# Sums of key and query inner products by TensorE identity products instead of VectorE reductions

## The chip, the cores and the metric

One core of a Trainium2 chip. The kernel is a single launch on that core; the metric is the device time of the launch in microseconds (us), median of several runs. Engines: PE (TensorE), DVE (VectorE), ACT (ScalarE), POOL (GpSimd), SP (which issues transfers).

## What is computed

A block of three residual layers on `x` of 8 x 512 x 128 (f32): half an expert layer, an attention-like recurrent layer, half an expert layer. The change lies in the middle one. Its core, cut down:

```python
q = q * rsqrt(sum(q * q, axis=-1) + 1e-12)      # 16 heads of 8 numbers
k = k * rsqrt(sum(k * k, axis=-1) + 1e-12)
def step(carry, x):                              # over 512 time steps
    vec, St = carry
    vec_new = u * rot(vec) + r * c
    pred  = einsum('bhij,bhi->bhj', St, k)
    delta = v - pred
    S_new = a * St + b * (k[..., :, None] * delta[..., None, :])
    read  = einsum('bhij,bhi->bhj', S_new, q)
    return (vec_new, S_new), (vec_new, read)
```

The reads and the `vec` states are normalised, multiplied by `W_out` and gated.

## The kernel before

**Tiling.** The 512 time steps are 4 blocks (`n`) of 128. Within a block the recurrence goes in 32 chunks of 4 steps (`NC` = 32, `CK` = 4). One partition holds one of the 8 x 16 = 128 pairs of batch and head. To take four steps at once, a chunk needs the inner products of its keys with its (scaled) keys one, two and three steps earlier, and of its queries with its keys zero to three steps earlier: per block 32 x (3 + 2 + 1) = 192 key products and 32 x (4 + 3 + 2 + 1) = 320 query products, each a sum over `HD` = 8 numbers.

**DVE**, `attention()`, per block: `recurrence(n)` (the 32 chunks, L1452 to L1476, which also sums read terms at L1434), then `between(n)`: it finishes the reads, prepares the keys of block n+1 (`key_norms`, `scale_keys`, `keys_to_start`, `keys_to_end`), forms the key products (`key_products`), scales the reads by their norms for PE (L1505, L1510), forms the query products (`query_products`), solves the small triangular systems (`solve`, L1412 and L1414), takes the layer's output `y` from PE (L1521) and adds it to `X` (L1525). Block 0 is prepared ahead of its recurrence by the same functions.

**The products.** `dots` multiplies elementwise (L1374: 3 multiplications for keys, 4 for queries) and sums over the 8 numbers with one reduction for each distance (L1379). Then each sum is scaled by a decay factor (L1389 keys, L1399 queries).

**PE**, in the order in which it is written: `stage(0)`, then for each n `stage(n+1)` and `project(n)`. A stage makes the projections of a block: L571, L592/L594, transposes L578, then the gate projection (two rounds of L613, a product with one row of ones, and L615), then sums of squares (L624, L626; stage 0 has L626 alone). The next stage starts with L452 and L571. `project(n)` ends with: squares of the reads L662, transposes of the reads L671, transposes of the scaled reads L681 (they wait for `mem_ready` from DVE's L1510), and two halves of `y`, each L689, L691 (again one row of ones) and L694.

**ACT** takes PE's results out of PSUM in order. Within block n it is queued: all evictions of stage n+1, ending with the gates (L926); then `keep_states(n, 0)` (L1037, L1038); then `addends(n, 2)` (L975). DVE's chunk 16 waits for that addend ahead of L1467. The evictions of stage n+1 are queued behind `addends(n, 1)`, which for n of 1 or more waits for `pre_done`, counted by DVE when `between(n-1)` has ended.

**POOL**: `rotation(n)`, some 76 us, then `read_terms(n)`, whose terms DVE sums from chunk 18 on.

Of the kernel before, what the change touches and what calls it, by code (L numbers as in the profile page):

```python
# [12 lines left out]
P = 128  # L13
B, S, D = 8, 512, 128
H, HD, KT = 16, 8, 4
E, I = 8, 512
CH = I // P
NB = S // P
# [21 lines left out]
CK = 4  # L40
NC = P // CK
PART = 8
PARTS = tuple(range(0, NC + 1, PART))
KEPT_CREDIT = 2
READS = CK * (len(PARTS) - 1)
SEG = 8
NG = P // SEG

# [72 lines left out]
def ring_of_project(n):  # L121

    return RING_ATT + STAGE_USES + n * BLOCK_USES + (STAGE_USES if n + 1 < NB else 0)
# [46 lines left out]
def macaron_kernel(nc, hidden, w_first, w_second, taps, tap_rows_in, bias_second, lane_consts, w_mem, w_vec, router_wt, gate_wt, up_wt, down_wt, out):  # L170
    ctx = ExitStack()
    with ctx:
# [3 lines left out]
        def sem(name):  # L176
            return ctx.enter_context(nc.semaphore(name))
# [18 lines left out]
        class Space:  # L196
# [47 lines left out]
        pred = during.take(2 * PART * CK * HD * (HD + 1)).rearrange("p (c t j i) -> p c t j i", t=CK, j=HD, i=HD + 1)  # L244
# [6 lines left out]
        score = terms_space[:, 0:10 * NC * HD]  # L251
        kk_raw = terms_space[:, 10 * NC * HD:10 * NC * HD + 3 * P].rearrange("p (d t) -> p d t", d=3)
        sq = score[:, 0:B * D].rearrange("p (b d) -> p b d", d=D)
        reads = post.take(HD * P).rearrange("p (t j) -> p t j", j=HD)

        late = Space(att.at)
# [62 lines left out]
        qk_raw = gate_up_ps[:, 3, 0:3 * P].rearrange("p (d t) -> p d t", d=3)  # L319
# [31 lines left out]
        att_free, ctrl_ready = sem("att_free"), sem("ctrl_ready")  # L351
        ang_reduced, sines_done, sincos_ready, qk_squared, q_ss_ready, k_std, pre_done = (
            sem(n) for n in ("ang_reduced", "sines_done", "sincos_ready", "qk_squared", "q_ss_ready", "k_std", "pre_done"))
        heads_in, k_squared, k_summed = sem("heads_in"), sem("k_squared"), sem("k_summed")
        halo_ready, pairs_used, vec_ready, vec_squared, chain_done = (
            sem(n) for n in ("halo_ready", "pairs_used", "vec_ready", "vec_squared", "chain_done"))
# [85 lines left out]
        def _(pe):  # L442
# [119 lines left out]
            def stage(n, U):  # L562
# [40 lines left out]
                for g in range(len(HEAD_ORDER)):  # L603
# [4 lines left out]
                    lane_group(u, [heads(r0 + r) for r in range(4)])  # L608
                    u += 1

                for half in range(2):
                    pe.wait_ge(turn_free, U + u + 1)
                    pe.matmul(bank(U + u), ones[0:1, :], over(lc[0:1, L_BOG:L_BOG + D], 1, 4), start=True, stop=False)  # L613
                    for k in range(4):
                        last = pe.matmul(bank(U + u)[:, k * D:(k + 1) * D], xnT[:, 4 * half + k, KT - 1:],  # L615
                                         first_w[:, PAIRS:], start=False, stop=(k == 3))
                    last.then_inc(turned, 1)
                    u += 1
# [10 lines left out]
                u += 1  # L629
                assert u == STAGE_USES  # L630

            def project(n, U):

                u = 0

# [31 lines left out]
                for half in range(2):  # L667
# [5 lines left out]
                    last.then_inc(turned, 1)  # L673
                    u += 1

                pe.wait_ge(mem_ready, 2 * (n + 1))
                for half in range(2):
                    pe.wait_ge(turn_free, U + u + 1)
# [4 lines left out]
                    last.then_inc(turned, 1)  # L683
                    u += 1

                for half in range(2):
                    pe.wait_ge(yv_ready, 2 * n + half + 1)
                    pe.wait_ge(turn_free, U + u + 1)
                    pe.matmul(bank(U + u), ident, yv[:, 4 * half:4 * half + 4, :].rearrange("p b d -> p (b d)"),  # L689
                              start=True, stop=False)  # L690
                    pe.matmul(bank(U + u), ones[0:1, :], over(lc[0:1, L_BOUT:L_BOUT + D], 1, 4), start=False, stop=False)  # L691
                    pe.wait_ge(memT_ready, 2 * n + half + 1)
                    for k in range(4):
                        last = pe.matmul(bank(U + u)[:, k * D:(k + 1) * D], memT[:, 4 * half + k, :],  # L694
                                         mem_w[:, :], start=False, stop=(k == 3))
                    last.then_inc(turned, 1)
                    u += 1
                assert u == PROJECT_USES

            def attention():  # L700
                pe.wait_ge(weights_ready, 1)
                stage(0, RING_ATT)
                for n in range(NB):
                    if n + 1 < NB:
                        stage(n + 1, ring_of_stage(n + 1))
                    project(n, ring_of_project(n))

            pe.wait_ge(c_in, 32)
            pe.wait_ge(consts_ready, 1)
# [8 lines left out]
        def _(act):  # L718
# [107 lines left out]
            def stage(n, U, first=False):  # L826
# [91 lines left out]
                    u += 1  # L918
                if first:
                    query_squares()  # L920
                if n >= 2:

                    act.wait_ge(att_free, n)
# [116 lines left out]

            def attention():
                stage(0, RING_ATT, first=True)
                place_values(0)
                lane_norms(0, RING_ATT)
                for n in range(NB):
                    more = n + 1 < NB
                    if n:
                        act.wait_ge(pre_done, n + 1)
                        addends(n, 1)
                    if more:  # L1050
                        stage(n + 1, ring_of_stage(n + 1))
                    keep_states(n, 0)
                    addends(n, 2)
                    if more:
                        act.activation(qk_sq[:, 1], k_t, ACT.Square)
# [12 lines left out]
                    memory_out(n, ring_of_project(n), more)  # L1068
# [12 lines left out]
        def _(dve):  # L1081
# [281 lines left out]
                    dve.tensor_tensor(ke_c[:, :, r], kb_c[:, :, r], over(now[CK - 2 - r][:, :, CK - 1], 2, HD), ALU.mult)  # L1363
                link(dve.tensor_copy(ke_c[:, :, CK - 1], kb_c[:, :, CK - 1]))

            def dots(a, outs, d0):

                a_c, kb_c, at, made = by_step(a), by_step(kb), 0, []
                flat = "p c r i -> p c (r i)"
                for d in range(d0, CK):  # L1370
                    n_r = CK - d
                    buf = score[:, at:at + NC * n_r * HD].rearrange("p (c r i) -> p c r i", c=NC, i=HD)
# [3 lines left out]
                    made.append((buf, outs[d - d0][:, :, d:]))  # L1376
                link(last)
                for buf, out_d in made:
                    last = dve.tensor_reduce(out_d, buf, AX.X, ALU.add)  # L1379
                link(last)  # L1380

            def key_products(n):

                if n:
                    dve.wait_ge(states_kept, kept(n - 1, 4))
                raw = [by_step(kk_raw[:, d, :]) for d in range(3)]
                dots(k_t, raw, 1)
                for d in range(1, CK):
                    last = dve.tensor_tensor(by_step(kk[:, (d - 1) * P:d * P])[:, :, d:], raw[d - 1][:, :, d:],  # L1389
                                             by_step(rk[:, d - 1, :])[:, :, d:], ALU.mult)  # L1390
                link(last)

            def query_products(n):

                dve.wait_ge(qk_squared, n + 1)
                raw = [by_step(qk[:, 0, :])] + [by_step(qk_raw[:, d, :]) for d in range(3)]
                dots(q_t, raw, 0)
# [91 lines left out]
            def between(n, U, more=True):  # L1489
# [38 lines left out]
            def attention():  # L1528
# [284 lines left out]
```

## Time and profile before

| | us |
|---|---|
| median of 3 runs (1252.5 to 1253.54) | 1252.65 |
| profiled execution, its own time | 1251.19 |
| its span | 1248.9 |

| engine | busy us | share of span |
|---|---|---|
| PE | 845.1 | 68% |
| DVE | 860.2 | 69% |
| ACT | 474.2 | 38% |
| POOL | 702.5 | 56% |

The span has three parts: the first expert layer to about 333 us, the recurrent layer to about 935 us, the second expert layer after it. The profiled execution is 2.3 us longer than its span and 1.46 us shorter than the median. The clock of PE is shown as PEclk: 0.50 is 1.2 GHz, 1.00 is 2.4 GHz. An f32 matmul of the program appears as two MATMUL records (8 matmuls are x16), a transpose as one. A matmul's mean duration overlaps its neighbour's, so the pace of a run of them is read from its length divided by its count.

### The profile page before, as it was taken

What the parts mean: (1) busy time and instruction counts of PE and PEld (TensorE: products, weight loads), DVE (VectorE), ACT (ScalarE), POOL (GpSimd) and SP (SyncE); (2) the same over time, 40 slices, a digit from 0 to 9 for tenths busy, and PEclk for the clock granted to TensorE, in tenths of its full rate; (3) what the DMA queues carried; (4) which work ended last, traced back from release to release, by engine and by line L of the source; (5) the groups of instructions that cost most, each with busy time, mean ns of one, the idle gap of its engine ahead of it and who ended that gap; (6) DMA issues with size and microseconds to landing.
All of it is one profiled execution on the core that took longest, in us unless ns stands there. A gap on an engine that the chain in (4) does not pass through costs nothing.

```text
span 1248.9 us, 19360 instructions
## 1 busy us (share of the span) xinstructions
PE 845.1 (68%) x5246; PEld 702.9 (56%) x5247; DVE 860.2 (69%) x1906; ACT 474.2 (38%) x878; POOL 702.5 (56%) x943
## 2 busy tenths in 40 slices
PE   6279999992969860797428971502046579999980
PEld 6269999992435450444324451302036479999980
DVE  5765555555859789991999649997936855555545
ACT  3654444441474442245412353201115634444430
POOL 2037777651059755985569843998420057777740
PEclk9989999996969865696656956555565689999995
DMA  9201111114110000000000000000005111111117
GB/s 337 68 24 48 46 47 48 44 40 110 34 35 18 0 1 0 18 0 1 0 1 0 1 1 0 0 0 0 1 8 208 54 36 48 46 49 46 46 35 202
DMA packets 48599, 53.09 MB, mean 43 GB/s; under 512 B 5528, under 2 KB 42784, under 8 KB 47776
## 3 DMA queue, kind: packets, MB, share of 16 engines
q1 hardware_dynamic: 39328, 33.57, 8.4%
q0 software_dynamic: 9216, 18.89, 5.1%
q8 instruction: 21, 0.34, 0.1%
q14 instruction: 34, 0.28, 0.1%
HBM read 35.66 MB, written 16.78 MB: 42 GB/s over the span
## 4 chain that ended last, share of the span: by engine, by line
PE 54%; DVE 25%; ACT 7%; POOL 7%; issue 5%; DMA 2%; DVEq 0%; SPq 0%; ACTq 0%; POOLq 0%; PEldq 0%
PE gate_up_ps L532 21%; PE xt_eo_ps L542 10%; PE turn L592 7%; DVE arena L1434 4%; DVE arena L1470 3%; DVE gate_up_ps L1476 2%; PE turn L472 2%; PE turn L594 2%; PE turn L571 2%; DVE xt_eo_ps L1467 2%; DVE arena L1457 2%; PE turn L490 2%; ACT arena L914 1%; PE xt_eo_ps L519 1%; POOL arena L1652 1%
## 5 line engine op out<-in xcount | busy, mean ns | idle before, releaser
L532 PE MATMUL gate_up_ps<-arena 128*128 128x128 f32 x2304 | 285.6, 278 | 0.0
L532 PEld LDWEIGHTS gate_up_ps<-arena 128*128 128x128 f32 x2304 | 273.4, 195 | 0.0
L1602 POOL DMA_INDIRECT arena<-xn_dram,token_of x144 | 142.6, 990 | 187.1 <-DVE token_of L1204 142.3
L1611 POOL DMA_INDIRECT y_dram<-arena,dest_of x144 | 149.6, 1039 | 85.8 <-issue 51.6
L1719 POOL TENSOR_TENSOR arena<-states,arena 128x512 f32<-128x512 f32 x64 | 81.1, 1267 | 130.8 <-DVE arena L1434 70.9
L542 PE MATMUL xt_eo_ps<-arena 128*128 x1152 | 152.4, 275 | 1.2 <-DVE arena L1240 1.2
L798 ACT ACTIVATE arena<-gate_up_ps 128x512 f32<-128x512 f32 x144 | 86.0, 597 | 172.3 <-PE gate_up_ps L532 171.1
L1231 DVE TENSOR_TENSOR arena<-arena,gate_up_ps 128x512 f32<-128x512 f32 x144 | 99.0, 688 | 70.2 <-ACT arena L798 58.3
L542 PEld LDWEIGHTS xt_eo_ps<-arena 128*128 128x128 f32 x1152 | 140.2, 192 | 1.6 <-issue 1.6
L1246 DVE COPY arena<-arena 128x512 f32 x144 | 62.3, 432 | 86.6 <-issue 86.4
L804 ACT ACTIVATE arena<-arena 128x512 f32 x144 | 90.8, 631 | 59.2 <-PE gate_up_ps L532 57.8
L660 PE MATMUL turn<-q_ss,lc 128*128 128x128 f32 x8 | 3.2, 502 | 152.3 <-ACT arena L1006 152.3
L1467 DVE TENSOR_REDUCE xt_eo_ps<-arena 128x32 f32<-128x288 f32 x128 | 57.6, 450 | 63.2 <-ACT arena L975 63.2
L592 PE MATMUL turn<-second_w,xnT 128*128 128x384 f32 (+1 forms) x256 | 92.7, 505 | 1.3
L660 PEld LDWEIGHTS turn<-q_ss,lc 128*128 128x128 f32 x8 | 2.0, 313 | 153.9 <-ACT arena L1006 153.9
L1470 DVE TENSOR_TENSOR arena<-arena,xt_eo_ps 128x256 f32<-128x256 f32 x128 | 79.1, 618 | 4.4
L592 PEld LDWEIGHTS turn<-second_w,xnT 128*128 128x128 f32 x256 | 46.0, 189 | 39.5 <-issue 15.0
L1652 POOL TENSOR_TENSOR arena<-arena 128x384 f32<-128x384 f32 x56 | 65.1, 1184 | 2.2
L1476 DVE TENSOR_REDUCE gate_up_ps<-arena 128x64 f32<-128x320 f32 x128 | 63.3, 495 | 4.4
L1434 DVE TENSOR_REDUCE arena<-arena 128x64 f32<-128x576 f32 (+1 forms) x64 | 54.3, 852 | 15.2 <-POOL arena L1722 12.4
L1240 DVE COPY arena<-xt_eo_ps 128x128 f32<-128x128 f32 x144 | 42.0, 292 | 24.7 <-PE xt_eo_ps L542 11.2
L1457 DVE TENSOR_TENSOR arena<-arena,gate_up_ps 128x256 f32<-128x256 f32 x128 | 53.4, 417 | 4.0 <-DVE gate_up_ps L1476 0.5
(252 smaller groups left out, 1642.4 us busy)
## 6 DMA issues: line engine op xcount, KB each, us to landing
arena<-y_dram SPq DMA_DIRECT2D x16, 512.0 KB, 5.6
xn_dram<-arena SPq DMA_DIRECT2D x10, 512.0 KB, 3.2
arena<-gate_wt SPq DMA_DIRECT2D x2, 2048.0 KB, 9.2
arena<-up_wt SPq DMA_DIRECT2D x2, 2048.0 KB, 13.6
arena<-down_wt SPq DMA_DIRECT2D x2, 2048.0 KB, 18.2
arena<-xn_dram,token_of POOLq DMA_INDIRECT x144, 2.5
y_dram<-arena,dest_of POOLq DMA_INDIRECT x144, 2.3
X<-hidden SPq DMA_DIRECT2D x4, 512.0 KB, 6.5
```

Of the source, the lines that this page charges most:

```text
L532: last = pe.matmul(ps[:, k % 2, c * P:(c + 1) * P], weights[:, k % 2, c * P:(c + 1) * P], xsT[:, k % 2, :], start=True, stop=True)
L542: last = pe.matmul(eo_ps[:, 0:D], hid[:, k % 2, c * P:(c + 1) * P], down_w[:, ds(e, 1), c, :].rearrange("p a d -> p (a d)"), start=(c == 0 ...
L592: pe.matmul(out_ps[:, 0:cols], xnT[:, b, j:j + P], second_w[:, j, 0:cols], start=(j == KT - 1), stop=False)
L798: act.activation(silu[:, k % 2, :], gate_ps[:, k % 2, :], ACT.Silu).then_inc(silu_ready, 1)
L804: act.activation(gate_now[:, k % 2, :], gate_w[:, ds(e, 1), :].rearrange("p a i -> p (a i)"), ACT.Copy).then_inc(gate_now_ready, 1)
L1231: dve.tensor_tensor(hid[:, k % 2, :], silu[:, k % 2, :], up_ps[:, k % 2, :], ALU.mult).then_inc(h_ready, 1)
L1434: dve.tensor_reduce(by_step(reads)[:, cs, r, :], terms[:, k % 4, 0:cs.stop - cs.start, :, 0:HD + r + 1], AX.X, ALU.add).then_inc(terms_use ...
L1467: k = mark(dve.tensor_reduce(de.rearrange("p (t j) -> p t j", j=HD), pred[:, at], AX.X, ALU.add))
L1470: link(dve.tensor_tensor(outer[:, :, 0:CK].rearrange("p (j i) s -> p s j i", i=HD), over(ke_c[:, c], 2, HD), over(de.rearrange("p (t j) -> ...
L1476: link(dve.tensor_reduce(state_ps[:, (c + 1) % NC, :], outer[:, :, :], AX.X, ALU.add))
L1602: pool.indirect_dma_start(out=rows[:, k, :], out_offset=None, in_=xn_dram, in_offset=bass.IndirectOffsetOnAxis(ap=token_of[:, j:j + 1], ax ...
L1611: pool.indirect_dma_start(out=y_dram, out_offset=bass.IndirectOffsetOnAxis(ap=dest_of[:, j:j + 1], axis=0), in_=eo[:, j % STORES, :], in_o ...
```

## The change

The multiplications stay on DVE. The reductions (L1379) go. In their place PE runs, for keys and again for queries, 8 matmuls with the identity as stationary operand: the i-th takes number i of every product (moving operand, one f32 in 8) and accumulates into the same PSUM region, 192 columns for keys (`k_sums`), 320 for queries (`q_sums`). DVE then scales out of PSUM. New names: `add_key_dots` and `add_query_dots` on PE; `key_factors` and `query_factors` on DVE; semaphores `k_dotted`, `q_dotted` (DVE to PE) and `k_added`, `q_added` (PE to DVE).

```diff
+                if n == 0:
+                    add_key_dots(0)
+                    add_query_dots(0)
                 for half in range(2):
                     pe.wait_ge(turn_free, U + u + 1)
                     pe.matmul(bank(U + u), ones[0:1, :], over(lc[0:1, L_BOG:L_BOG + D], 1, 4), start=True, stop=False)
...
+            def add_dots(n, out, dots, dotted, added):
+
+                pe.wait_ge(dotted, n + 1)
+                if n:
+                    pe.wait_ge(states_kept, (len(PARTS) - 1) * n + KEPT_CREDIT)
+                terms = dots.rearrange("p (x i) -> p x i", i=HD)
+                for i in range(HD):
+                    last = pe.matmul(out, ident, terms[:, :, i], start=(i == 0), stop=(i == HD - 1))
+                last.then_inc(added, 1)
...
+                if more:
+                    add_key_dots(n + 1)
                 pe.wait_ge(mem_ready, 2 * (n + 1))
...
+                if more:
+                    add_query_dots(n + 1)
                 for half in range(2):
                     pe.wait_ge(yv_ready, 2 * n + half + 1)
...
                 if first:
                     query_squares()
+                    place_values(0)
...
-            def dots(a, outs, d0):
+            def dots(a, out, d0, done):
...
-                link(last)
-                for buf, out_d in made:
-                    last = dve.tensor_reduce(out_d, buf, AX.X, ALU.add)
-                link(last)
+                last.then_inc(done, 1)
...
+            def key_products(n):
+
+                dots(k_t, k_dots_later if n else k_dots_first, 1, k_dotted)
+                link(dve.tensor_copy(rk_kept, rk))
+
+            def key_factors(n):
+
+                dve.wait_ge(k_added, n + 1)
+                for d, raw in enumerate(summed(k_sums, 1), 1):
+                    last = dve.tensor_tensor(by_step(kk[:, (d - 1) * P:d * P])[:, :, d:], raw,
+                                             by_step(rk_kept[:, d - 1, :])[:, :, d:], ALU.mult)
                 link(last)
...
+            def query_factors(n):
+
+                dve.wait_ge(q_added, n + 1)
+                raw = summed(q_sums, 0)
+                dve.tensor_copy(by_step(qk[:, 0, :]), raw[0])
                 for d in range(1, CK):
-                    last = dve.tensor_tensor(by_step(qk[:, d, :])[:, :, d:], raw[d][:, :, d:],
+                    last = dve.tensor_tensor(by_step(qk[:, d, :])[:, :, d:], raw[d],
                                              by_step(decay[:, d - 1, 1:])[:, :, d:], ALU.mult)
...
                     key_products(n + 1)
+                    query_products(n + 1)
...
                 if more:
-                    query_products(n + 1)
+                    key_factors(n + 1)
                     solve(n + 1)
+                    query_factors(n + 1)
...
                 key_products(0)
                 query_products(0)
+                key_factors(0)
                 solve(0)
+                query_factors(0)
```

The copy `rk_kept` takes the key factors (3 x 128) from PSUM to SBUF. `place_values(0)` on ACT moves ahead of the gate evictions of stage 0.

PE's queue at the end of stage 0, before: transposes (L578), gate projection (L613, L615), sums of squares (L626), then stage 1 (L452, L571).

```order
L578 MATMUL turn<-lc,arena 128x128 x26
L613 MATMUL turn<-lc,ones 128x512
L615 MATMUL turn<-first_w,xnT 128x128 x4
L613 MATMUL turn<-lc,ones 128x512
L615 MATMUL turn<-first_w,xnT 128x128 x4
L626 MATMUL turn<-lc,arena 128x128 x8
L452 MATMUL turn<-lc,xn 128x128 x8
```

The same place after the change, where the transposes are L585, the gate projection L623 and L625, the sums of squares L636 and stage 1 begins with L459:

```order
L585 MATMUL turn<-lc,arena 128x128 x26
L649 MATMUL gate_up_ps<-arena,lc 128x192 x8
L649 MATMUL gate_up_ps<-arena,lc 128x320 x8
L623 MATMUL turn<-lc,ones 128x512
L625 MATMUL turn<-first_w,xnT 128x128 x4
L623 MATMUL turn<-lc,ones 128x512
L625 MATMUL turn<-first_w,xnT 128x128 x4
L636 MATMUL turn<-lc,arena 128x128 x8
L459 MATMUL turn<-lc,xn 128x128 x8
```

Both runs of identity products (L649) now stand ahead of the gate projection, and each waits for DVE.

PE's queue in `project(n)` after the change, from the transposes of the reads (L697, before L671) over those of the scaled reads (L709, before L681) to the first half of `y` (L719 to L724, before L689 to L694):

```order
L697 MATMUL turn<-lc,arena 128x64 x16
L649 MATMUL gate_up_ps<-arena,lc 128x192 x8
L709 MATMUL turn<-lc,arena 128x128 x8
L649 MATMUL gate_up_ps<-arena,lc 128x320 x8
L719 MATMUL turn<-arena,lc 128x512
L721 MATMUL turn<-lc,ones 128x512
L724 MATMUL turn<-mem_w,arena 128x128 x4
```

The key sums stand ahead of L709, the query sums ahead of both halves of `y`; before, nothing stood in either place. On DVE, between two recurrences, after the change (L1404 multiplications, L1548 and L1553 the scaling of the reads, L1426 key factors, L1454 the first step of `solve`):

```order
L1404 TENSOR_TENSOR arena<-arena,gate_up_ps 128x256
L1420 COPY arena<-xt_eo_ps 128x384
L1404 TENSOR_TENSOR arena<-arena,gate_up_ps 128x1024
L1404 TENSOR_TENSOR arena<-arena,gate_up_ps 128x768
L1404 TENSOR_TENSOR arena<-arena,gate_up_ps 128x512
L1404 TENSOR_TENSOR arena<-arena,gate_up_ps 128x256
L1548 RECIPROCAL read_norms<-read_norms 128x128
L1553 TENSOR_TENSOR arena<-turn,read_norms 128x512 x2
L1426 TENSOR_TENSOR xt_eo_ps<-gate_up_ps,arena 128x32x3
L1426 TENSOR_TENSOR xt_eo_ps<-gate_up_ps,arena 128x32x2
L1426 TENSOR_TENSOR xt_eo_ps<-gate_up_ps,arena 128x32
L1454 TENSOR_TENSOR gate_up_ps<-arena,xt_eo_ps 128x1536
```

The query multiplications moved ahead of the scaling of the reads, and no reduction is left.

## Rows read from the trace of the kernel before

**Rows 1.** DVE's waits, 390 to 935 us: engine, line <- releaser: total us, times, longest.

```profile
DVE xt_eo_ps L1467 <- ACT arena L975: 63.2, 3, 26.2
DVE arena L1434 <- POOL arena L1722: 12.4, 5, 7.2
```

**Rows 2.** Timeline of ACT, 436 to 445 us: start, duration, engine, line, operation [idle before].

```profile
439.71 0.60 ACT L926 ACTIVATE arena<-turn 128x512 f32<-128x512 f32 x1 [3.41 <-PE turn L615]
...
441.19 0.66 ACT L975 ACTIVATE arena<-arena 128x256 f32<-128x256 f32 x1
```

**Rows 3.** Timeline of DVE, block 0, the wait in chunk 16.

```profile
441.98 0.46 DVE L1467 TENSOR_REDUCE xt_eo_ps<-arena 128x32 f32<-128x288 f32 x1 [11.12 <-ACT arena L975]
```

**Rows 4.** Timeline of PE from the end of stage 0 into stage 1.

```profile
368.59 2.07 PE L613 MATMUL turn<-lc,ones 1*128 1x512 f32 x2
...
376.46 3.89 PE L626 MATMUL turn<-lc,arena 128*128 128x128 f32 x16
...
382.22 5.50 PE L571 MATMUL turn<-first_w,xnT 128*128 128x320 f32 x16 [0.79 <-ACTq L838]
```

**Rows 5.** Timeline of DVE, preparation of block 0.

```profile
375.23 1.88 DVE L1374 TENSOR_TENSOR arena<-arena,gate_up_ps 128x768 f32<-128x768 f32 x3
...
379.60 3.01 DVE L1374 TENSOR_TENSOR arena<-arena,gate_up_ps 128x1024 f32<-128x1024 f32 x4
```

**Rows 6.** Timeline of DVE between the recurrences of blocks 0 and 1.

```profile
500.06 0.41 DVE L1364 COPY arena<-gate_up_ps 128x256 f32<-128x256 f32 x1
...
501.75 1.88 DVE L1374 TENSOR_TENSOR arena<-arena,gate_up_ps 128x768 f32<-128x768 f32 x3
503.67 1.87 DVE L1379 TENSOR_REDUCE arena<-arena 128x96 f32<-128x768 f32 x3
...
507.11 1.29 DVE L1510 TENSOR_TENSOR arena<-turn,read_norms 128x512 f32<-128x512 f32 x2
508.32 3.00 DVE L1374 TENSOR_TENSOR arena<-arena,gate_up_ps 128x1024 f32<-128x1024 f32 x4
511.36 1.22 DVE L1379 TENSOR_REDUCE arena<-arena 128x128 f32<-128x1024 f32 x1
512.49 1.87 DVE L1379 TENSOR_REDUCE gate_up_ps<-arena 128x96 f32<-128x768 f32 x3
...
522.50 1.29 DVE L1521 TENSOR_TENSOR arena<-turn,arena 128x512 f32<-128x512 f32 x2
523.82 1.41 DVE L1525 TENSOR_TENSOR X<-X,arena 128x1024 f32<-128x1024 f32 x1
```

**Rows 7.** Timeline of PE in the same stretch.

```profile
504.54 1.67 PE L671 MATMUL turn<-lc,arena 64*128 64x64 f32 x16
508.45 1.97 PE L681 MATMUL turn<-lc,arena 128*128 128x128 f32 x8 [2.25 <-ACTq L1017]
510.39 2.04 PE L689 MATMUL turn<-arena,lc 128*128 128x512 f32 x2
...
517.83 1.12 PE L691 MATMUL turn<-lc,ones 1*128 1x512 f32 x2
518.88 1.16 PE L694 MATMUL turn<-mem_w,arena 128*128 128x128 f32 x8
```

**Rows 8.** PE by stretches: us, busy (instructions), PEclk granted, DMA share, GB/s.

```profile
368.60:376.60 8.00, 8.00 (x22) 0.50 0.00 1
382.20:395.90 13.70, 13.54 (x41) 1.00 0.13 38
...
504.50:506.20 1.70, 1.70 (x17) 1.00 0.00 0
```

**Rows 9.** Timeline of PE, the sums of squares in stage 2.

```profile
590.13 4.09 PE L624 MATMUL turn<-arena,lc 128*128 128x128 f32 x16 [4.02 <-ACT arena L952]
594.05 3.84 PE L626 MATMUL turn<-lc,arena 128*128 128x128 f32 x16
```

**Rows 10.** Timeline of DVE in block 3, its first wait for POOL.

```profile
868.03 0.75 DVE L1434 TENSOR_REDUCE arena<-arena 128x64 f32<-128x576 f32 x1 [7.22 <-POOL arena L1722]
```

More of the change, by code:

```diff
@@ L45 @@
 READS = CK * (len(PARTS) - 1)
+K_DOTS = NC * sum(range(1, CK))
+Q_DOTS = K_DOTS + NC * CK
 SEG = 8
@@ L243, in macaron_kernel @@
         during = Space(att.at)
-        pred = during.take(2 * PART * CK * HD * (HD + 1)).rearrange("p (c t j i) -> p c t j i", t=CK, j=HD, i=HD + 1)
+        during_space = during.take(2 * PART * CK * HD * (HD + 1))
+        pred = during_space.rearrange("p (c t j i) -> p c t j i", t=CK, j=HD, i=HD + 1)
         outer = during.take(HD * HD * (CK + 1)).rearrange("p (x s) -> p x s", s=CK + 1)
@@ L249, in macaron_kernel @@
         terms = terms_space.rearrange("p (k c j x) -> p k c j x", k=4, j=HD, x=3 * CK)
-        score = terms_space[:, 0:10 * NC * HD]
-        kk_raw = terms_space[:, 10 * NC * HD:10 * NC * HD + 3 * P].rearrange("p (d t) -> p d t", d=3)
-        sq = score[:, 0:B * D].rearrange("p (b d) -> p b d", d=D)
+        q_dots = terms_space[:, 0:Q_DOTS * HD]
+        rk_kept = terms_space[:, Q_DOTS * HD:Q_DOTS * HD + 3 * P].rearrange("p (d t) -> p d t", d=3)
+        k_dots_first = during_space[:, 0:K_DOTS * HD]
+        k_dots_later = region[:, 3 * HD * P:3 * HD * P + K_DOTS * HD]
+        sq = terms_space[:, 0:B * D].rearrange("p (b d) -> p b d", d=D)
         reads = post.take(HD * P).rearrange("p (t j) -> p t j", j=HD)
@@ L318, in macaron_kernel @@
         kb = gate_up_ps[:, 1:3, :].rearrange("p b (t i) -> p (b t) i", i=HD)
-        qk_raw = gate_up_ps[:, 3, 0:3 * P].rearrange("p (d t) -> p d t", d=3)
+        k_sums = gate_up_ps[:, 3, 0:K_DOTS]
+        q_sums = gate_up_ps[:, 0, HD * HD:HD * HD + Q_DOTS]
         fwd = gate_up_ps[:, 1:4, :].rearrange("p b x -> p (b x)")
@@ L353, in macaron_kernel @@
             sem(n) for n in ("ang_reduced", "sines_done", "sincos_ready", "qk_squared", "q_ss_ready", "k_std", "pre_done"))
+        k_dotted, k_added, q_dotted, q_added = (sem(n) for n in ("k_dotted", "k_added", "q_dotted", "q_added"))
         heads_in, k_squared, k_summed = sem("heads_in"), sem("k_squared"), sem("k_summed")
@@ L630, in stage, with add_key_dots, add_query_dots, project @@
                 assert u == STAGE_USES
-            def project(n, U):
+            def add_dots(n, out, dots, dotted, added):
[6 more added lines that the diff above has]
+                last.then_inc(added, 1)
+            def add_key_dots(n):
+                add_dots(n, k_sums, k_dots_later if n else k_dots_first, k_dotted, k_added)
+            def add_query_dots(n):
+                add_dots(n, q_sums, q_dots, q_dotted, q_added)
+            def project(n, U, more):
                 u = 0
@@ L705, in attention @@
                         stage(n + 1, ring_of_stage(n + 1))
-                    project(n, ring_of_project(n))
+                    project(n, ring_of_project(n), n + 1 < NB)
             pe.wait_ge(c_in, 32)
@@ L1042, in attention @@
                 stage(0, RING_ATT, first=True)
-                place_values(0)
                 lane_norms(0, RING_ATT)
@@ L1364, in keys_to_end @@
                 link(dve.tensor_copy(ke_c[:, :, CK - 1], kb_c[:, :, CK - 1]))
-            def dots(a, outs, d0):
-                a_c, kb_c, at, made = by_step(a), by_step(kb), 0, []
+            def dots(a, out, d0, done):
+                a_c, kb_c, at = by_step(a), by_step(kb), 0
                 flat = "p c r i -> p c (r i)"
@@ L1371, in dots @@
                     n_r = CK - d
-                    buf = score[:, at:at + NC * n_r * HD].rearrange("p (c r i) -> p c r i", c=NC, i=HD)
+                    buf = out[:, at:at + NC * n_r * HD].rearrange("p (c r i) -> p c r i", c=NC, i=HD)
                     at += NC * n_r * HD
@@ L1375, in dots, with summed @@
                                              kb_c[:, :, 0:n_r, :].rearrange(flat), ALU.mult)
-                    made.append((buf, outs[d - d0][:, :, d:]))
-                link(last)
-                for buf, out_d in made:
-                    last = dve.tensor_reduce(out_d, buf, AX.X, ALU.add)
-                link(last)
-            def key_products(n):
[L1384 to L1390, printed above, removed]
+                last.then_inc(done, 1)
+            def summed(sums_ps, d0):
+                at, made = 0, []
+                for d in range(d0, CK):
+                    n_r = CK - d
+                    made.append(sums_ps[:, at:at + NC * n_r].rearrange("p (c r) -> p c r", c=NC))
+                    at += NC * n_r
+                return made
+            def key_products(n):
+                dots(k_t, k_dots_later if n else k_dots_first, 1, k_dotted)
[5 more added lines that the diff above has]
+                                             by_step(rk_kept[:, d - 1, :])[:, :, d:], ALU.mult)
                 link(last)
@@ L1395, in query_products @@
                 dve.wait_ge(qk_squared, n + 1)
-                raw = [by_step(qk[:, 0, :])] + [by_step(qk_raw[:, d, :]) for d in range(3)]
-                dots(q_t, raw, 0)
+                dots(q_t, q_dots, 0, q_dotted)
+            def query_factors(n):
+                dve.wait_ge(q_added, n + 1)
+                raw = summed(q_sums, 0)
+                dve.tensor_copy(by_step(qk[:, 0, :]), raw[0])
                 for d in range(1, CK):
-                    last = dve.tensor_tensor(by_step(qk[:, d, :])[:, :, d:], raw[d][:, :, d:],
+                    last = dve.tensor_tensor(by_step(qk[:, d, :])[:, :, d:], raw[d],
                                              by_step(decay[:, d - 1, 1:])[:, :, d:], ALU.mult)
```

## The prediction

> **What bounds the kernel now.** The shares of busy time come first: PE 68%, DVE 69%, neither full, so the bound changes from stage to stage. The change touches only the recurrent layer, so the next view is DVE's waits in it [rows 1]. Two groups matter. At L1467 DVE waits three times, 63.2 us in all, the longest 26.2, for an addend from ACT. At L1434 it waits 12.4 us in all for POOL, the longest 7.2.
>
> The first wait is followed back. In block 0 DVE stands 11.12 us at chunk 16 [rows 3]. The addend it needs ended on ACT right after the second gate eviction, L926 at 439.71 us, which had itself waited 3.41 us for PE's L615 [rows 2]. So the wait ends with the last product of stage 1 on PE. In stage 1 PE runs almost without a gap (13.54 busy us of the first 13.70 [rows 8]) from L571 at 382.22 [rows 4]. Before it, PE went from L613 at 368.59 to L626 at 376.46 and on to L571, again without a stop of its own. The path of block 0 is therefore PE's queue from 368.59 us on, and DVE's preparation of block 0 is beside it, with 11.1 us to spare.
>
> In blocks 1 and 2 the same wait is about 26 us each. There, stage n+1 starts only after ACT has seen the end of DVE's `between`, whose last instruction starts at 523.82 [rows 6]. So the time from one such end to the next is the stage on PE, then chunks 16 to 31 and `between` on DVE. Every microsecond by which `between(0)` or `between(1)` gets longer or shorter is passed on.
>
> In block 3 there is no stage left. DVE's first wait for POOL, 7.22 us in chunk 18 [rows 10], ends a chain on POOL that started when the recurrence of block 2 ended, ahead of `between(2)`. So what is won in `between(2)` is lost in that wait, and up to 7.2 us more there would be hidden.
>
> **DVE's own share, between two recurrences.** Removed are the six smaller reductions and the large one: 1.87 for the keys, 1.22 and 1.87 for the queries [rows 6], 5.0 us. Added are two copies. The key factors are 384 elements a partition; a copy of 256 out of PSUM takes 0.41 [rows 6], so I take 0.55. The copy of 128 query sums is taken at 0.25. DVE's work shrinks by 4.1 to 4.2 us. If DVE alone set the end, that is the gain in each of `between(0)` and `between(1)`.
>
> **PE's share, price of the sums.** Each run has 8 matmuls, 16 records: 192 columns for keys, 320 for queries. At the clock of 1.00, L571 has exactly 320 columns and 16 records in 5.50 us [rows 4, 8]: 5.5 for the queries. 128 columns at that clock take 1.16 / 8 = 0.145 a record [rows 7], so 192 lie between 0.145 and 0.344; I take 0.21, 3.4 us for the keys. At 0.50, 128 columns take 4.09 / 16 = 0.256 [rows 9] and 512 take 1.02 (2.04 / 2 in L689 [rows 7]); in between, 192 columns are 0.37, 6.0 us for the keys, and 320 are 0.62, 9.9 us for the queries.
>
> **Block 0.** PE's two runs stand ahead of L613 there. The key products end on DVE at 375.23 + 1.88 = 377.1 us [rows 5]; PE, ready at 368.6, has to wait 8.5 us. It starts at the low clock. The transposes and sums after idleness at 500 us had reached 1.00 by the time of L671 [rows 7, 8], some 4 us in; so 4 us of the key run pass at 0.37 a record and the rest at 0.21, 5.1 us, to 382.2. The query products are ready (377.1 + 0.55 + 3.01 = 380.7), and their sums take 5.5 us, to 387.7. The gate projection follows. Before, it took 8.0 us wholly at 0.50 [rows 8]; at the full clock it would be about 4.5. Which applies is open, since half of it are products with a single row, through which the clock did not rise; I take 6.2, to 393.9. From L626 to L571 it was 382.22 - 376.46 = 5.8 us [rows 4]; at the full clock throughout 4.2; I take 5.0, to 398.9. L571 starts 16.7 us later than at 382.22; I use 16.5. The ends: 12.5 (key run, gates and L626 all at 1.00) and 24.4 (all at 0.50). DVE begins its recurrence some 2.5 us earlier, but its wait in chunk 16 only grows by that: nothing covers the loss, and ACT's moved `place_values` is done long before PE needs ACT.
>
> **Between(0) and between(1).** PE's L671 ends at 504.54 + 1.67 = 506.2 [rows 7], at clock 1.00 [rows 8]. The key products are there at 503.6, so the key sums run at once: 3.4, to 509.6. DVE meanwhile has copied, multiplied for the queries (to 507.2), and scaled the reads by 509.5, 1.1 us later than before. L681 follows without the old gap, 8 records at 0.145, to 510.8. The query sums take 5.5, to 516.3. Only then come the halves of `y`. At 1.00 a half is 1.1 (as L691) + 1.16 (L694) + about 1.05 = 3.3 us. Both are 6.6, to 522.9. At 0.50 they are 12, to 528.3. In the trace the pair started low and ended high: 510.39 to 520.04 [rows 7], 9.65 us, which would be 525.95. DVE needs the second half for its second L1521, which started at 522.50 + 0.65 = 523.15 [rows 6]. So this end moves by -0.2, +5.2 or +2.8 us, and DVE, which would be ready 4.1 us earlier, waits for PE instead. I take 8.2 us for the pair, +1 us, nearer to the high clock, since nothing stops PE ahead of it any more. Key factors (509.6 on PE, 509.5 on DVE) cost DVE no wait worth counting; the query factors neither (sums at 516.3, `solve` ends near 517.6).
>
> **Sum.** +16.5 in block 0, +1 twice, 0 in `between(2)`, whose +1 hides behind POOL's 7.2 us: +18.5 us. The profiled execution would go from 1251.19 to 1269.7; on the median of 1252.65, which is 1.46 above it, 1271.2 us.
>
> **A rule that speaks against the change.** With the identity as stationary operand the moving operand is read one f32 in eight. In the trace L624 reads like that and L626 reads its moving operand contiguously, both at low clock: 4.09 against 3.84 us for 16 records [rows 9], 0.016 us a record. So at that pace the step costs next to nothing, and my sum has no term for it. The Trainium skill, "SBUF — State Buffer", section "Door 1: The DMA port swizzle", says that SBUF serves f32 at full bandwidth only up to a step of four elements, and that every crossing to a new 16-byte line pays. By that rule a step of eight would be slow. The rows at 0.50 do not bear it out; no row shows such a read at 1.00.
>
> **Rivals.**
> 1. *The strided read does not follow the clock.* The sums then take their low-clock times always, 6.0 and 9.9. Block 0: 377.1 + 6.0 + 9.9 + 6.2 + 5.0 = 404.2, +22. Between: 506.2 + 6.0 + 1.2 + 9.9 + 8.2 = 531.5, +8.3 each, of which 1.1 shows even in `between(2)`. Together +40, 1292 us. For it: nothing shown at 1.00. Against: rows 9. The rule of the Trainium skill above would give this. Chance 8%.
> 2. *The clock falls in the single-row products* and stays low through the gate projection of block 0 and both halves of `y`: 387.7 + 8.0 + 5.8 = 401.5, +19.3; between +5.2 each; +30, 1282 us. For it: 8 us of L613 and L615 at 0.50. 15%.
> 3. *DVE sets the end of between.* PE stays high and a little quicker than I price it, so -3 each, and block 0 costs 13: +7, 1260 us. 9%.
> 4. *Faster.* The 11.1 us wait in chunk 16 is not set by PE's queue at 368.6, so that block 0's delay is absorbed, and each of the two betweens gives its 4.1: -8.2, 1244.4 us. It is decided at a delay of 8.2 us in L571's start. Against it: an unbroken chain PE, ACT, DVE [rows 2 to 4]. 4%, and 2% for a mixture that ends within 0.2%.
>
> **How the numbers follow.** The forecast has 62%, with 1264 to 1278 of its own. The range 1259 to 1284 takes in most of rivals 2 and 3 and leaves out rival 1, rival 4 and the tail of 2, under 2 in 10. A measurement tells 0.2% (2.5 us) from no change: faster 4%, same 2%, slower 94%.
>
> **What would show it.** In the new profile: PE idle some 8.5 us ahead of the first identity products; L571 of stage 1 near 399 us; chunk 16 of block 0 waiting near 30 us instead of 11.1; DVE's L1521 waiting for PE in every between; key sums near 3.4 and query sums near 5.5 us at the high clock; a first wait for POOL in block 3 a few us from 7.2. The prediction is wrong if stage 1 starts less than 12 us late, or if the halves of `y` are ready before DVE asks for them.

## The result and the profile after

The changed kernel takes 1283.55 us (median of 4 runs, 1282.81 to 1284.13) against 1252.58 for the kernel before: a ratio of 1.0246, 95% interval 1.0228 to 1.0263. It is 31 us slower, where 18.5 were forecast. The profiled execution has a span of 1280.5 us, 31.6 more than before.

DVE's waits in the recurrent layer (engine, line, releaser: total us, times, longest), to be set beside [rows 1]:

```profile
DVE xt_eo_ps L1509 <- ACT arena L1006: 84.2, 4, 27.1
DVE arena L1565 <- PE turn L724: 24.9, 8, 8.2
DVE xt_eo_ps L1426 <- PE gate_up_ps L649: 10.6, 4, 2.7
...
DVE arena L1439 <- PE gate_up_ps L649: 7.5, 4, 2.1
```

The addend waits (L1509, before L1467) grew from 63.2 to 84.2 us. A fourth one is among them, 5.0 us in chunk 8 of block 0: on ACT its addend comes behind the evictions of the late stage 1. Three kinds of wait for PE are new: for the halves of `y` in every block (L1565; before, 8.2 us and only in the last one), for the key sums (L1426) and for the query sums (L1439).

Timeline of PE from the end of stage 0 into stage 1, which answers to [rows 4]:

```profile
376.94 15.12 PE L649 MATMUL gate_up_ps<-arena,lc 128*128 128x192 f32 x32 [8.49 <-DVE arena L1404]
391.99 1.12 PE L623 MATMUL turn<-lc,ones 1*128 1x512 f32 x2
...
396.17 3.97 PE L636 MATMUL turn<-lc,arena 128*128 128x128 f32 x16
...
402.00 5.49 PE L578 MATMUL turn<-first_w,xnT 128*128 128x320 f32 x16 [0.79 <-ACTq L868]
```

PE idles 8.49 us, then the two runs of identity products (L649) take from 376.94 to 391.99. Stage 1 starts at 402.00 (before: 382.22). DVE's wait in chunk 16 of block 0, answering to [rows 3]:

```profile
461.69 0.46 DVE L1509 TENSOR_REDUCE xt_eo_ps<-arena 128x32 f32<-128x288 f32 x1 [26.05 <-ACT arena L1006]
```

It ended at 461.69 instead of 441.98: block 0 costs 19.7 us. The stretches of this part, all engines (after the length: busy us and instructions of PE, PEld, DVE, ACT, POOL, then PEclk):

```profile
376.90:381.00 4.10, 4.07 (x12) 3.48 (x13) 3.46 (x5) 0.00 (x0) 3.86 (x6) 0.60 0.00 0
...
384.50:392.00 7.50, 7.50 (x15) 2.42 (x13) 6.27 (x6) 0.00 (x0) 7.11 (x10) 1.00 0.00 0
392.00:396.20 4.20, 4.20 (x22) 2.56 (x21) 3.75 (x10) 0.60 (x1) 3.97 (x6) 1.00 0.00 0
396.20:400.00 3.80, 3.80 (x19) 3.80 (x18) 3.63 (x10) 0.60 (x1) 3.56 (x5) 1.00 0.00 0
...
526.50:531.50 5.00, 5.00 (x16) 3.90 (x15) 2.52 (x5) 0.33 (x1) 4.92 (x3) 0.66 0.02 5
...
534.00:542.00 8.00, 8.00 (x15) 2.92 (x14) 5.74 (x7) 0.00 (x0) 7.53 (x11) 1.00 0.00 0
```

Between the recurrences of blocks 0 and 1, PE ([rows 7]) and then DVE ([rows 6]):

```profile
524.25 1.67 PE L697 MATMUL turn<-lc,arena 64*128 64x64 f32 x16
525.85 5.83 PE L649 MATMUL gate_up_ps<-arena,lc 128*128 128x192 f32 x16
531.49 1.06 PE L709 MATMUL turn<-lc,arena 128*128 128x128 f32 x8
532.38 9.37 PE L649 MATMUL gate_up_ps<-arena,lc 128*128 128x320 f32 x16
541.58 1.04 PE L719 MATMUL turn<-arena,lc 128*128 128x512 f32 x2
...
543.60 1.16 PE L724 MATMUL turn<-mem_w,arena 128*128 128x128 f32 x8
544.59 1.02 PE L719 MATMUL turn<-arena,lc 128*128 128x512 f32 x2
```

```profile
521.48 1.88 DVE L1404 TENSOR_TENSOR arena<-arena,gate_up_ps 128x768 f32<-128x768 f32 x3
...
523.86 3.01 DVE L1404 TENSOR_TENSOR arena<-arena,gate_up_ps 128x1024 f32<-128x1024 f32 x4
...
531.71 0.51 DVE L1426 TENSOR_TENSOR xt_eo_ps<-gate_up_ps,arena 128x96 f32<-128x96 f32 x3 [2.65 <-PE gate_up_ps L649]
...
541.86 0.29 DVE L1439 COPY arena<-gate_up_ps 128x128 f32<-128x128 f32 x1 [2.08 <-PE gate_up_ps L649]
...
547.79 0.69 DVE L1565 TENSOR_TENSOR arena<-turn,arena 128x512 f32<-128x512 f32 x1 [2.21 <-PE turn L724]
```

The key products start at 521.48 (501.75 before), so this stretch is shifted by 19.73 us. The second half of `y` is taken at 547.79; less the shift that is 528.06, where it was 523.15: 4.9 us late. From the chunk-16 wait of block 0 to that of block 2 (461.69 to 764.88, before 441.98 to 734.88) it takes 10.3 us more, 5.15 for each between on average: 5.7 the first time and 4.6 the second. L578 of the next stage (L571 before), partly at the low clock in both kernels, takes 7.66 us after the first between (before 7.06) and 6.87 after the second (before 7.29).

The rest, by the first wait for POOL in block 3 (868.03 before [rows 10]):

```profile
898.15 0.75 DVE L1476 TENSOR_REDUCE arena<-arena 128x64 f32<-128x576 f32 x1 [2.58 <-POOL arena L1768]
```

It is 30.1 us later: 19.7 + 2 x 5.15 + 0.1. The 5 us of `between(2)` vanished in this wait, which fell from 7.22 to 2.58 us. Two smaller things follow behind it. In the last `project` the clock of PE, 0.86 before in the stretch with `y`, is 0.50 now, though no instruction there has changed, and `X` is complete 3.1 us later still. Stretches of PE, before and after (us, busy and instructions, PEclk, DMA share, GB/s):

```profile
926.00:930.00 4.00, 4.00 (x14) 0.86 0.00 0
```

```profile
956.00:960.00 4.00, 4.00 (x6) 0.50 0.00 0
```

The second expert layer then runs 1.6 us shorter. 30.1 + 3.1 - 1.6 = 31.6.

### The profile page after: what moved, and what is told of

It reads as the page before. It is cut to its first block, busy times and chain, and to the rows that moved or that the text cites. A ratio compares the mean times of both kernels' runs of the same rounds, so it can differ in the third digit from the quotient of the medians.

```text
span 1280.5 us, 19606 instructions
## 1 busy us (share of the span) xinstructions
PE 889.0 (69%) x5374; PEld 723.5 (57%) x5375; DVE 843.5 (66%) x1886; ACT 474.0 (37%) x878; POOL 702.9 (55%) x943
## 4 chain that ended last, share of the span: by engine, by line
PE 58%; DVE 22%; ACT 7%; POOL 6%; issue 5%; DMA 1%; DVEq 0%; SPq 0%; ACTq 0%; POOLq 0%; PEldq 0%
PE gate_up_ps L539 20%; PE xt_eo_ps L549 10%; PE turn L599 7%; PE gate_up_ps L649 4%; DVE arena L1476 3%; DVE arena L1512 3%; DVE gate_up_ps L1518 2%; PE turn L479 2%; PE turn L601 2%; PE turn L578 2%; DVE xt_eo_ps L1509 2%; PE turn L497 2%; DVE arena L1499 2%; POOL arena L1698 1%; PE xt_eo_ps L526 1%
## 5 line engine op out<-in xcount | busy, mean ns | idle before, releaser
L1509 DVE TENSOR_REDUCE xt_eo_ps<-arena 128x32 f32<-128x288 f32 x128 | 57.6, 450 | 84.2 <-ACT arena L1006 84.2
L649 PE MATMUL gate_up_ps<-arena,lc 128*128 128x192 f32 (+1 forms) x128 | 60.7, 644 | 8.5 <-DVE arena L1404 8.5
L1476 DVE TENSOR_REDUCE arena<-arena 128x64 f32<-128x576 f32 (+1 forms) x64 | 54.3, 853 | 10.6 <-POOL arena L1768 7.8
## 6 DMA issues: line engine op xcount, KB each, us to landing
arena<-down_wt SPq DMA_DIRECT2D x2, 2048.0 KB, 18.5
```

The source lines that it names most:

```text
L649: last = pe.matmul(out, ident, terms[:, :, i], start=(i == 0), stop=(i == HD - 1))
L1476: dve.tensor_reduce(by_step(reads)[:, cs, r, :], terms[:, k % 4, 0:cs.stop - cs.start, :, 0:HD + r + 1], AX.X, ALU.add).then_inc(terms_use ...
```

## The experiments

Two things stood open. Why do the identity products take 0.35 us a record (192 columns) and 0.575 (320 columns), when the clock is 1.00 for all of the query sums? And is block 0's delay really passed on?

**e1: steps.** The eight products of a run read with different steps, two products with each, so this run leaves out the right sums.

```diff
-                terms = dots.rearrange("p (x i) -> p x i", i=HD)
-                for i in range(HD):
-                    last = pe.matmul(out, ident, terms[:, :, i], start=(i == 0), stop=(i == HD - 1))
+                size = dots.shape[-1] // HD
+                read = lambda step: dots[:, 0:size * step].rearrange("p (x s) -> p x s", s=step)[:, :, 0]
+                for i in range(2):
+                    pe.matmul(out, ident, read(1), start=(i == 0), stop=False)
...
```

> The changed kernel, but the 8 identity products of a run read their moving operand with steps of 1, 1, 2, 2, 4, 4, 8 and 8 f32 instead of always 8, from the same region (the sums are then those of other products; counts, columns and waits are the same). In the changed kernel a record of 192 columns takes 0.35 us and one of 320 columns 0.575 us at a granted clock of 1.00. Theory (the price is that of the strided read, and it does not follow the clock): in the query sums between blocks 0 and 1, at clock 1.00, step 8 keeps 0.575 us a record, step 1 takes about 0.30 (L571 with 320 columns: 0.344), steps 2 and 4 lie at or between these. Rival (the price belongs to the target region, the identity operand or to DVE working beside it): all steps take 0.575.

The query sums between blocks 0 and 1, steps 1, 2, 4 and 8 from above, 4 records each:

```profile
530.50 1.24 PE L650 MATMUL gate_up_ps<-arena,lc 128*128 128x320 f32 x4
531.58 1.28 PE L652 MATMUL gate_up_ps<-arena,lc 128*128 128x320 f32 x4
532.70 2.41 PE L654 MATMUL gate_up_ps<-arena,lc 128*128 128x320 f32 x4
534.94 2.48 PE L656 MATMUL gate_up_ps<-arena,lc 128*128 128x320 f32 x4
537.24 1.04 PE L726 MATMUL turn<-arena,lc 128*128 128x512 f32 x2
```

The clock is 1.00 throughout, and L726 marks the end of the run. By their starts: 0.27, 0.28, 0.56 and 0.575 us a record (one profile; its time, 1275.01 us, says little). The target region and the identity are the same for all four, so the price is that of the read; that the place in the run does not make it, e3 and e6 show, where whole runs are quick. A step of 2 is free; a step of 4 already costs nearly all of it. In the key run of block 0, 192 columns, the products with steps 1 and 2 run at 0.50 and those with step 8 at 1.00:

```profile
376.98 1.65 PE L650 MATMUL gate_up_ps<-arena,lc 128*128 128x192 f32 x4 [8.49 <-DVE arena L1411]
378.43 1.49 PE L652 MATMUL gate_up_ps<-arena,lc 128*128 128x192 f32 x4
379.71 1.54 PE L654 MATMUL gate_up_ps<-arena,lc 128*128 128x192 f32 x4
381.08 1.56 PE L656 MATMUL gate_up_ps<-arena,lc 128*128 128x192 f32 x4
382.46 1.26 PE L650 MATMUL gate_up_ps<-arena,lc 128*128 128x320 f32 x4
```

At the low clock step 1 takes (378.43 - 376.98) / 4 = 0.36 us a record and step 2 0.32; at the full one step 8 takes 0.345. So at 0.50 reads without a penalty are about as slow as the strided one, and the step hardly shows. Nor does the strided read get quicker at 1.00: in the changed kernel the key sums between blocks 0 and 1, at a mean clock of 0.66, take (531.49 - 525.85) / 16 = 0.35 us a record, no more than step 8 at 1.00 here. The Trainium skill, "SBUF — State Buffer", section "Door 1: The DMA port swizzle", asks for at least two accesses to a 16-byte line for full bandwidth. The run agrees: a step of 2 hits each line twice and is free. The section also counts a step of four f32 as free; here that step took 0.56 us, about twice the 0.27 of a contiguous read, and the measurement decides.

One thing more stands in this run. Its gate projection starts at 389.33 at full clock, as in the changed kernel, but does not keep it:

```profile
389.33 1.12 PE L623 MATMUL turn<-lc,ones 1*128 1x512 f32 x2
...
391.88 2.07 PE L623 MATMUL turn<-lc,ones 1*128 1x512 f32 x2
```

It takes 6.4 us in place of 4.2, so that stage 1 starts at 401.50, only 0.5 us earlier than in the changed kernel, although the sums are 2.7 us shorter.

**e2, e3: contiguous for PE.** The products stored number by number; DVE either reads with a step of 8 (e2) or scatters single f32 (e3).

```diff
-                terms = dots.rearrange("p (x i) -> p x i", i=HD)
+                terms = dots.rearrange("p (i x) -> p i x", i=HD)
...
-                    last = pe.matmul(out, ident, terms[:, :, i], start=(i == 0), stop=(i == HD - 1))
+                    last = pe.matmul(out, ident, terms[:, i], start=(i == 0), stop=(i == HD - 1))
...
+                by_number = out.rearrange("p (i x) -> p i x", i=HD)
...
-                    buf = out[:, at:at + NC * n_r * HD].rearrange("p (c r i) -> p c r i", c=NC, i=HD)
+                    buf = by_number[:, :, at:at + NC * n_r].rearrange("p i (c r) -> p c r i", c=NC)
```

(e3 as shown; e2 lets the three operands run over `p i c r`.)

> The changed kernel with the products stored number by number: DVE iterates over the number first, reading its inputs with a step of 8 and writing contiguously, and every identity product reads a contiguous run of 192 or 320 f32. Theory (strided read): key sums 3.0 us and query sums 4.8 at clock 1.00 instead of 5.6 and 9.2; stage 1 starts 4.5 us earlier, each between ends up to 6.8 us earlier: 1283.5 - 4.5 - 2 x 6.8 = 1265 us, if the multiplications on DVE stay at 1.88 and 3.01 us. Rival (the price is elsewhere): 1283.5.

> As e2_contig_in, but DVE reads as before and scatters its output with a step of 192 or 320 f32. Theory: the same gain on PE, 1265 us if a scattered write costs DVE nothing. If it costs DVE what an outer product with an output step of 5 costs in the recurrence (0.62 instead of 0.42 us for 256 elements), the multiplications take 2.8 and 4.5 us in place of 1.88 and 3.01, and the time is 3 to 5 us above that of e2_contig_in. Rival (price elsewhere): 1283.5 or more.

Measured: 1278.32 us for e2 (ratio 1.0191, 1.0174 to 1.0208; its runs spread from 1273.0 to 1279.5) and 1271.86 for e3 (1.0136, 1.0119 to 1.0153), the kernel before at 1254.35 beside them. PE and DVE of e3 between blocks 0 and 1:

```profile
522.26 2.87 PE L649 MATMUL gate_up_ps<-arena,lc 128*128 128x192 f32 x16
528.03 1.92 PE L709 MATMUL turn<-lc,arena 128*128 128x128 f32 x8 [2.90 <-ACTq L1048]
529.75 5.37 PE L649 MATMUL gate_up_ps<-arena,lc 128*128 128x320 f32 x16
```

```profile
517.78 2.90 DVE L1404 TENSOR_TENSOR arena<-arena,gate_up_ps 128x768 f32<-128x768 f32 x3
...
521.11 4.77 DVE L1404 TENSOR_TENSOR arena<-arena,gate_up_ps 128x1024 f32<-128x1024 f32 x4
```

PE's key sums fall from 5.8 to 2.87 us, the query sums from 9.37 to 5.37. But DVE's multiplications rise from 1.88 and 3.01 to 2.90 and 4.77 (e2: 3.05 and 4.99), and PE now idles 2.90 us ahead of L709. Against the changed kernel's 1283.55 us, e2 won 5.2 and e3 11.7, less than the 18 expected: DVE pays for such a step as well, on its inputs or its output. The allowance for it in e3's expectation, 2.8 and 4.5 us, was about right; e2's condition, that the multiplications keep their time, did not hold. e3 was expected 3 to 5 us above e2 and came 6.5 below it. The profiles do not settle that: the one of e2 is of its shortest run, 1273.01 us with a span of 1270.7, close to e3's 1270.2, while its three other runs took 1278.2 to 1279.5 us. Why they did stays open.

**e4: block 0 on DVE.** Two reductions into the same PSUM regions, PE's queue in stage 0 as before.

```diff
-                if n == 0:
-                    add_key_dots(0)
-                    add_query_dots(0)
...
                 key_products(0)
+                dve.wait_ge(k_dotted, 1)
+                dve.tensor_reduce(k_sums, k_dots_first.rearrange("p (x i) -> p x i", i=HD), AX.X, ALU.add).then_inc(k_added, 1)
...
```

> The changed kernel, but block 0's sums are made by two reductions on DVE, so PE's queue at the end of stage 0 is that of the kernel before. Theory (block 0's loss is PE's queue, passed on whole): 1283.5 - 19.9 = 1263.6 us, and DVE waits about 11 us in chunk 16 of block 0. Rival (the loss there is absorbed and the time comes from the betweens): 1283.5 within 2 us.

Measured: 1263.99 us, ratio 1.0076 (1.0059 to 1.0092). 1263.6 was expected. Stage 1 starts at 381.45 us, the wait in chunk 16 of block 0 is 11.2 us, and the addend waits are 63.5 us, as before the change:

```profile
381.45 5.50 PE L578 MATMUL turn<-first_w,xnT 128*128 128x320 f32 x16 [0.79 <-ACTq L865]
```

```profile
DVE xt_eo_ps L1506 <- ACT arena L1003: 63.5, 3, 26.2
```

That chunk-16 wait ends at 441.21 us, 20.5 ahead of the changed kernel, and the first wait for POOL in block 3 ends at 876.89, 21.3 ahead. Block 0's delay is PE's queue and was passed on whole. (The profiled run is the shortest, 1260.03 us; the three others took 1263.8 to 1264.7.)

**e5: block 0's sums behind the gate projection.**

```diff
-                if n == 0:
-                    add_key_dots(0)
-                    add_query_dots(0)
                 for half in range(2):
...
                     last.then_inc(turned, 1)
                     u += 1
+                if n == 0:
+                    add_key_dots(0)
+                    add_query_dots(0)
```

> The changed kernel, but block 0's two runs of identity products stand behind the gate projection of stage 0 instead of ahead of it, so PE does that projection while DVE forms the products. In the changed kernel PE idled 8.5 us ahead of the first identity product, and stage 1 started at 402.0 us. Theory (what counts is PE's queue as a whole, and the gate projection, once ahead of them, runs at 0.50 and takes 8.0 us instead of 4.2): the identity products still start at 376.9 and end at 392.0, stage 1 starts at 397.8, 4.2 us earlier: 1279.3 us. Rival (the idle 8.5 us are what was lost): 1275.0 us.

Measured: 1278.7 us, ratio 1.0193 (1.0177 to 1.0209); expected 1279.3.

```profile
369.15 2.07 PE L620 MATMUL turn<-lc,ones 1*128 1x512 f32 x2
...
377.73 15.12 PE L650 MATMUL gate_up_ps<-arena,lc 128*128 128x192 f32 x32 [0.50 <-DVE arena L1405]
...
398.38 5.49 PE L578 MATMUL turn<-first_w,xnT 128*128 128x320 f32 x16 [0.79 <-ACTq L869]
```

The idle time is down to 0.50 us, yet stage 1 starts only 3.6 us earlier: the gate projection takes 8 us at 0.50 here, and took 4.2 at 1.00 behind the sums. The 8.5 us of idleness were mostly not a loss of their own.

**e6: pairs.** DVE writes runs of two f32, PE reads with a step of 2, block 0 on DVE.

```diff
-                terms = dots.rearrange("p (x i) -> p x i", i=HD)
+                terms = dots.rearrange("p (h x l) -> p h x l", h=HD // 2, l=2)
...
-                    last = pe.matmul(out, ident, terms[:, :, i], start=(i == 0), stop=(i == HD - 1))
+                    last = pe.matmul(out, ident, terms[:, i // 2, :, i % 2], start=(i == 0), stop=(i == HD - 1))
...
+                in_pairs = out.rearrange("p (h x l) -> p x h l", h=HD // 2, l=2)
```

> Block 0's sums on DVE as in e4_b0_vector, and the products stored in pairs of numbers: DVE writes runs of two f32, PE reads with a step of 2. e1_steps showed that a step of 2 costs PE as little as a step of 1; e2 and e3 showed that DVE takes 1.6 times as long when it reads with a step of 8 or scatters single f32. Theory 1 (runs of two f32 cost DVE nothing): multiplications 1.88 and 3.01 us, sums 2.9 and 4.5 us, each between ends 2.8 us earlier than in the kernel before: 1252.6 - 5.6 = 1247 us. Theory 2 (DVE pays as for single f32, 2.8 and 4.7 us): each between ends 1.8 us later than before, as in e3: 1256 us.

Measured: 1250.24 us, ratio 0.9963 (0.995 to 0.9976), the kernel before at 1253.23. DVE, then PE, between blocks 0 and 1:

```profile
502.04 1.89 DVE L1402 TENSOR_TENSOR arena<-arena,gate_up_ps 128x768 f32<-128x768 f32 x3
...
504.42 3.01 DVE L1402 TENSOR_TENSOR arena<-arena,gate_up_ps 128x1024 f32<-128x1024 f32 x4
...
521.29 0.69 DVE L1562 TENSOR_TENSOR arena<-turn,arena 128x512 f32<-128x512 f32 x1 [2.21 <-PE turn L721]
```

```profile
506.39 2.99 PE L646 MATMUL gate_up_ps<-arena,lc 128*128 128x192 f32 x16
...
510.61 4.65 PE L646 MATMUL gate_up_ps<-arena,lc 128*128 128x320 f32 x16
```

DVE's 1.89 and 3.01 us are unchanged, PE needs 2.99 and 4.65. Theory 1 holds for both prices. The second half of `y` is taken 19.25 us after the start of the key products, where it was 21.4 before (523.15 - 501.75), so 2.1 us are won in this between and not 2.8. From one chunk-16 wait to the next 1.5 and 2.6 us are won. The time, 1250 instead of 1247, fell short too, and the profile (1250.88 us) shows where. The first wait for POOL in block 3 ends at 864.42 us, 3.6 earlier than before; but the last `project` runs at 0.50 up to the middle of the second half of `y`, and the last addition to `X` starts at 933.23, where it was 933.47. So in this run the clock there took the gain back. Against e4, which differs only in where the products lie, the median is 14 us lower.

**e7: y ahead of the query sums.** In PE's queue `add_query_dots(n + 1)` goes behind both halves of `y`; on DVE:

```diff
                     key_factors(n + 1)
                     solve(n + 1)
-                    query_factors(n + 1)
...
                 dve.sem_inc(att_free, 1)
+                if more:
+                    dve.sem_inc(pre_done, 1)
+                    query_factors(n + 1)
```

(and a semaphore that keeps ACT from overwriting `decay` ahead of `query_factors`.)

> As e6_pairs_b0, and the query sums stand behind both halves of y in PE's queue; DVE takes y and updates X ahead of the query factors, and counts pre_done right after X. Theory 1 (y then waits only for DVE's solve; the query sums lie beside it): the next stage starts about 5 us earlier than in the kernel before, in two blocks: 1243 us. Theory 2 (DVE pays for pairs): 2 to 3 us later in each, 1248 us. Rival (PE's query sums delay the next stage's first products as much as they delayed y): equal to e6 within 2 us.

Measured: 1245.16 us, ratio 0.9925 (0.991 to 0.994). PE between blocks 0 and 1:

```profile
516.31 4.66 PE L647 MATMUL gate_up_ps<-arena,lc 128*128 128x320 f32 x16
...
522.81 5.50 PE L579 MATMUL turn<-first_w,xnT 128*128 128x320 f32 x16 [0.97 <-ACTq L866]
```

Key products started at 501.11 here (501.75 before), so stage 2 starts at 522.81 where 526.67 would be the old place: 3.9 us earlier. L579 then takes 5.50 us at 1.00, where the kernel before needed 7.06 and 7.29 in the two later stages. From one chunk-16 wait to the next this makes 5.2 and 4.9 us less than before, near the 5 of theory 1. The first wait for POOL in block 3 ends at 857.60 us, 10.4 earlier; of that the last `project`, with both halves of `y` at 0.50 here, gave 4.6 back, and the time is 2 us above theory 1's 1243. `y` no longer waits for the query sums, and DVE waits for `y` in the last block alone. This version beats both kernels.

## Why the prediction was right, and where not

The direction was right. The time, 1283.55 us, lies in the range of 1259 to 1284, half a microsecond from its edge; the size was 31 us in place of 18.5. That it stayed inside is partly luck: the sums were priced 16.3 us too low (4.5 in block 0, 5.9 in each between), and the clock terms named below 6.4 us too high; without the second error the time would have come out near 1290, by this estimate, and outside.

*The bound and its chain* were right. PE's queue from the end of stage 0 sets block 0, DVE's wait in chunk 16 grew to 26.05 us with 5.0 more in chunk 8 (about 30 was forecast), e4 gave the delay back whole, and `between(2)` hid behind POOL (7.22 to 2.58 us).

*The price of the sums* was the step that failed: the working took 10.6 us for both runs of block 0 and 8.9 in each between, letting them follow the clock as L571 does. They took 15.1 and 14.8. The first rival, the strided read that does not follow the clock, is what happened, at nearly its own prices (6.0 and 9.9 expected, 5.6 and 9.2 measured); it had been given 8%. e1 shows the cause, and e3 and e6 show the sums at 2.9 and 4.65 to 5.4 us once PE reads contiguously or in pairs. The prediction also counted no wait for the key and query factors; between blocks 0 and 1 DVE stood 2.65 and 2.08 us for them, ahead of waits for `y` that end later. One row ahead of the change could have told it. L626 reads its stationary operand with the same step, so [rows 9] sets two strided reads side by side and could not clear the step. And in [rows 4] most of L626's 3.89 us lie at full clock, with the pace it has at 0.50 in [rows 9]. Stretches of PE before, in L626:

```profile
378.00:380.00 2.00, 2.00 (x10) 1.00 0.00 0
```

The prediction said that no row shows such a read at 1.00. That holds for a moving operand only. After the change L636 again took 3.97 us for 16 records, 0.24 each, all at 1.00 (stretch from 396.20 above); with a contiguous stationary operand of the same size L724 took 1.16 / 8 = 0.145.

*The clock in the single-row products* went the other way. I had put the gate projection at 6.2 us and a pair of `y` halves at 8.2, between two clocks. Entered at 1.00, both stayed there: 4.2 us (391.99 to 396.17) and 6.0 (541.58 to 547.59). The second rival, which had the clock fall there, did not occur in this profile; in e1 it did, for most of the gate projection (6.4 us). What decides it was not tested. So two errors cancelled in part. Block 0: 16.7 + 4.5 for the sums, - 2.0 for the gates, + 0.8 for L626 to L571 is 20.0, with 19.8 measured for the start of stage 1. Between: the prediction's figures give 516.3 + 8.2 = 524.5, which is +1.35 and was rounded to +1. With + 5.9 for the sums, - 0.3 for L709 and - 2.2 for `y` that is 4.8, with 4.9 measured between blocks 0 and 1; DVE starts 0.2 after PE's last product of `y`. The first rival's 1292 us was 9 too high, and 6.4 of that are the mid-way clock terms (2.0 and twice 2.2), which it kept.

*The clock of the last `project`* (+3.1 us) had no term, and no experiment was made for it. The other profiles show that the change alone does not decide it: in e4 the first half of `y` takes 3.6 us (934.72 to 938.33), about as before the change (925.85 to 929.54), while in e6 and e7 it takes 5.8 us, as in the changed kernel (955.98 to 961.82). Why stays open.

## What to carry to other kernels

- A sum moved to TensorE by identity products is a read, and its layout decides: with a step of 8 f32 it cost twice what it cost with 2, at full clock (0.575 against 0.28 us for 320 columns). Pairs of f32 were free on both sides here.
- Ask of each row that gives a price at which clock it was taken; a read that looks free at the low clock can be the bound at the high one.
- Work added to an in-order queue costs wherever the next consumer stands behind it: move it behind what is waited for (e7), and keep it out of the stage in which that queue is the path (e4).

## What the runs showed of the hardware that was not expected

- A strided f32 read by PE, moving or stationary, took about 1.8 ns a column at either clock (0.35 us for 192 columns, 0.575 for 320, 0.24 for the 128 of L636, where L626 at 0.50 takes the same); steps of 1 and 2 took 0.27 and 0.28 us for 320 columns at 1.00, steps of 4 and 8 took 0.56 and 0.575.
- DVE multiplications of f32 took 1.5 to 1.7 times as long with inputs of step 8 (3.05 and 4.99 us) or with a scattered output of single f32 (2.90 and 4.77) in place of 1.88 and 3.01, and no longer with an output in pairs.
- The same instructions of the last `project` ran at 0.86 in one kernel and at 0.50 in the other, 3 us apart.
- The gate projection, entered at 1.00, kept that clock in the changed kernel (4.2 us) and fell to 0.50 within it in e1 (6.4 us).
